# Plain output columns moved to the middle, low rank matmuls 512 columns wide, base weight loaded by block

## The diff under test

The plain columns are moved from the first 96 to the middle 96 (464 to 559), so each half of 512 columns is one block of 464 and 48 plain columns. A block's product is written to 464 columns of its bank, at the start (left block) or at column 48 (right block). `lora_b` is 512 columns wide and covers a half; `lora_b_plain` is gone. VectorE adds the plain bank's base part before the low rank adds instead of after them, and the four last adds of an element are 512 wide. Tile 0 is stored after its last wide add. The base weight's two column blocks are loaded by four transfers (one per block, all four k rows) in place of eight (one per k row, both column blocks).

```diff
-    PLAIN, N1, N2 = slice(0, NP), slice(NP, NP + NH), slice(NP + NH, D)
+    DH = D // 2
+    HALF = NP // 2
+    N1, PLAIN, N2 = slice(0, NH), slice(NH, NH + NP), slice(NH + NP, D)
+    H1, H2 = slice(0, DH), slice(DH, D)
+    AT1, AT2 = slice(0, NH), slice(HALF, DH)
...
-            def load_upper(j):
-                sp.dma_start(hi_raw[:, j, T4:T3 + 1, :], base_t[:, j, NP:D].rearrange("p (s n) -> p s n", n=NH)).then_inc(upper_in, 16)
-            def load_lower(j):
-                sp.dma_start(st_raw[:, j, T4:T3 + 1, :], base_t[:, j + KH, NP:D].rearrange("p (s n) -> p s n", n=NH)).then_inc(lower_in, 16)
+            def load_block(dst, half, cols, landed):
+                sp.dma_start(dst, base_t[:, half * KH:(half + 1) * KH, cols]).then_inc(landed, 16)
...
+            load_block(hi_raw[:, :, T4, :], 0, N1, r00_in)
+            load_block(hi_raw[:, :, T3, :], 0, N2, r01_in)
+            load_block(st_raw[:, :, T4, :], 1, N1, r10_in)
+            load_block(st_raw[:, :, T3, :], 1, N2, r11_in)
...
             def store_element(b, last=False):
-                sp.wait_ge(pl_added, b + 1)
+                sp.wait_ge(z_added, z_adds(b, 2))
                 store(b, 0, slice(0, D))
                 if last:
                     sp.wait_ge(v_added, b + 1)
-                    store(b, 1, N2)
-                    store(b, 1, PLAIN)
+                    store(b, 1, H2)
                 sp.wait_ge(x_added, x_adds(b, 4))
-                store(b, 1, N1 if last else slice(0, D))
+                store(b, 1, H1 if last else slice(0, D))
...
             def add_plain(b):
-                dve.wait_ge(pl_ps_done, 2 * b + 2)
+                dve.wait_ge(ar_done, 2 * b + 2)
...
             # VectorE, end of stage2 (the first element's adds change in the same way)
+                add_plain(b)
+                dve.wait_ge(pl_added, b + 1)
                 dve.wait_ge(w_ps_done, b + 1)
-                add(0, N1, w_ps[:, 0:NH]).then_inc(w_added, 1)
+                add(0, H1, w_ps[:, 0:DH]).then_inc(w_added, 1)
-                add(0, N2, z_ps[:, 0:NH]).then_inc(z_added, 1)
+                add(0, H2, z_ps[:, 0:DH]).then_inc(z_added, 1)
-                add(1, N2, v_ps[:, 0:NH]).then_inc(v_added, 1)
-                add_plain(b)
+                add(1, H2, v_ps[:, 0:DH]).then_inc(v_added, 1)
-                add(1, N1, x_ps[:, 0:NH]).then_inc(x_added, 1)
+                add(1, H1, x_ps[:, 0:DH]).then_inc(x_added, 1)
...
-            def product(ps, y_block, block_of, begins=True):
-                dst = ps[:, 0:NH]
+            def product(ps, y_block, block_of, begins=True, at=AT1):
+                dst = ps[:, at]
...
-            def lora_b(t, dst, cols, begins=False):
+            def lora_b(t, ps, cols, begins=False):
+                dst = ps[:, 0:DH]
...
-                lora_b(0, w_ps[:, 0:NH], N1).then_inc(w_ps_done, 1)
-                lora_b(0, z_ps[:, 0:NH], N2).then_inc(z_ps_done, 1)
-                lora_b(1, v_ps[:, 0:NH], N2, begins=True).then_inc(v_ps_done, 1)
-                for t in range(NT):
-                    lora_b_plain(t).then_inc(pl_ps_done, 1)
+                lora_b(0, w_ps, H1).then_inc(w_ps_done, 1)
+                lora_b(0, z_ps, H2).then_inc(z_ps_done, 1)
+                lora_b(1, v_ps, H2, begins=True).then_inc(v_ps_done, 1)
...
-                lora_b(1, x_ps[:, 0:NH], N1).then_inc(x_ps_done, 1)
+                lora_b(1, x_ps, H1).then_inc(x_ps_done, 1)
```

More of the change, by code:

```diff
@@ L51, in adaln_ffn_kernel @@
     PL = AR + NP
-    PLAIN, N1, N2 = slice(0, NP), slice(NP, NP + NH), slice(NP + NH, D)
-    assert 2 * PL <= 512 and NH <= 512 and OC == 2 * KH and NT == 2 and NB >= 4
+    DH = D // 2
[3 more added lines that the diff above has]
+    AT1, AT2 = slice(0, NH), slice(HALF, DH)
+    assert 2 * PL <= 512 and DH <= 512 and OC == 2 * KH and NT == 2 and NB >= 4
     ORDER = [o for j in range(KH) for o in (j, j + KH)]
@@ L165, in adaln_ffn_kernel @@
         pl_in = [sem(f"pl_in{h}") for h in range(2)]
-        upper_in = sem("upper_in")
-        lower_in = sem("lower_in")
+        r00_in = sem("r00_in")
+        r01_in = sem("r01_in")
+        r10_in = sem("r10_in")
+        r11_in = sem("r11_in")
         b_in = sem("b_in")
@@ L224, in adaln_ffn_kernel @@
         v_ps_done = sem("v_ps_done")
-        pl_ps_done = sem("pl_ps_done")
         x_added = sem("x_added")
@@ L365, in _ @@
             sp.wait_ge(stored[0], 16 * (NB - 1))
-            sp.wait_ge(stored[1], 16 * (NB + 1))
+            sp.wait_ge(stored[1], 16 * NB)
         @block.scalar
@@ L475, in _ @@
                 if c == 6:
-                    act.wait_ge(upper_in, 16 * KH)
+                    act.wait_ge(r00_in, 16)
                     act.wait_ge(w_lo_done, split(0, OC - 1))
                     block_hi(B00, hi_raw[:, :, T4, :])
-            act.wait_ge(lower_in, 16 * KH)
+            act.wait_ge(r10_in, 16)
             block_hi(B10, st_raw[:, :, T4, :])
@@ L483, in _ @@
             ar_part(0)
+            act.wait_ge(r11_in, 16)
             block_hi(B11, st_raw[:, :, T3, :])
@@ L632, in stage2 @@
                 dve.wait_ge(x_ps_done, x_adds(b, 1))
-                add(0, N1, x_ps[:, 0:NH]).then_inc(x_added, 1)
+                add(0, N1, x_ps[:, AT1]).then_inc(x_added, 1)
                 routing_gates(b)
                 dve.wait_ge(z_ps_done, z_adds(b, 1))
-                add(1, N2, z_ps[:, 0:NH]).then_inc(z_added, 1)
+                add(1, N2, z_ps[:, AT2]).then_inc(z_added, 1)
                 if second:
@@ L641, in stage2 @@
                 dve.wait_ge(x_ps_done, x_adds(b, 2))
-                add(0, N2, x_ps[:, 0:NH]).then_inc(x_added, 1)
+                add(0, N2, x_ps[:, AT1]).then_inc(x_added, 1)
                 make_hwt_lo(b)
@@ L650, in stage2 @@
                 dve.wait_ge(z_added, z_adds(b, 1))
-                add(1, N2, x_ps[:, 0:NH]).then_inc(x_added, 1)
+                add(1, N2, x_ps[:, AT1]).then_inc(x_added, 1)
                 if second:
@@ L700, in block_sum_1 @@
             def block_sum_1():
-                dve.wait_ge(upper_in, 16 * KH)
+                dve.wait_ge(r00_in, 16)
+                dve.wait_ge(r01_in, 16)
                 nc.vector.tensor_tensor(r_t1, r01, r00, ALU.subtract).then_inc(t_done, 1)
             def block_sum_2():
-                dve.wait_ge(lower_in, 16 * KH)
+                dve.wait_ge(r11_in, 16)
                 dve.wait_ge(t_done, 1)
@@ L788, in _ @@
             dve.wait_ge(p1_done, 1)
-            add(0, N2, w_ps[:, 0:NH]).then_inc(p1_added, 1)
+            add(0, N2, w_ps[:, AT1]).then_inc(p1_added, 1)
             t1_lo()
@@ L792, in _ @@
             dve.wait_ge(p1_done, 2)
-            add(1, N2, x_ps[:, 0:NH]).then_inc(p1_added, 1)
+            add(1, N2, x_ps[:, AT1]).then_inc(p1_added, 1)
             routing_gates(0)
@@ L808, in _ @@
             dve.wait_ge(res_biased, 2)
+            add_plain(0)
+            dve.wait_ge(pl_added, 1)
             dve.wait_ge(w_ps_done, 1)
-            add(0, N1, w_ps[:, 0:NH]).then_inc(w_added, 1)
+            add(0, H1, w_ps[:, 0:DH]).then_inc(w_added, 1)
             dve.wait_ge(z_ps_done, 1)
-            add(0, N2, z_ps[:, 0:NH]).then_inc(z_added, 1)
+            add(0, H2, z_ps[:, 0:DH]).then_inc(z_added, 1)
             dve.wait_ge(x_ps_done, 1)
-            add(1, N1, x_ps[:, 0:NH]).then_inc(x_added, 1)
-            add_plain(0)
+            add(1, H1, x_ps[:, 0:DH]).then_inc(x_added, 1)
             dve.wait_ge(v_ps_done, 1)
-            add(1, N2, v_ps[:, 0:NH]).then_inc(v_added, 1)
+            add(1, H2, v_ps[:, 0:DH]).then_inc(v_added, 1)
             element(1)
@@ L882, in lora_b @@
                 return nc.tensor.matmul(dst, hwt_lo[:, t, :], b_hi[:, cols], start=False, stop=True, skip_group_check=skip)
[L884 to L887, removed]
             def transposes():
@@ L907, in first_stage2 @@
                 pe.wait_ge(t_lo_done, 1)
-                product(z_ps, y_block(0, 0), T1)
+                product(z_ps, y_block(0, 0), T1, at=AT2)
                 pe.wait_ge(hw_done, 1)
@@ L911, in first_stage2 @@
                 pe.wait_ge(blocks_lo_done, 3)
-                product(z_ps, y_block(1, 0), B11, begins=False)
+                product(z_ps, y_block(1, 0), B11, begins=False, at=AT2)
                 pe.wait_ge(b_lo_done, 1)
                 pe.wait_ge(hwt_lo_done, 1)
-                lora_b(0, w_ps[:, 0:NH], N1).then_inc(w_ps_done, 1)
-                lora_b(0, z_ps[:, 0:NH], N2).then_inc(z_ps_done, 1)
-                lora_b(1, x_ps[:, 0:NH], N1).then_inc(x_ps_done, 1)
-                for t in range(NT):
-                    lora_b_plain(t).then_inc(pl_ps_done, 1)
-                product(v_ps, y_block(0, 1), T1)
-                product(v_ps, y_block(1, 1), B11, begins=False)
-                lora_b(1, v_ps[:, 0:NH], N2).then_inc(v_ps_done, 1)
+                lora_b(0, w_ps, H1).then_inc(w_ps_done, 1)
+                lora_b(0, z_ps, H2).then_inc(z_ps_done, 1)
```

(18 more changed lines are left out.)

## What the kernel has to compute

```python
w = L0_cond_weight[itok_B_3_7]                       # adapter of each of 8 elements, 1024 x 1024
h_in = jnp.einsum('bsi,boi->bso', x, w)              # stage 1: y, 256 x 1024 per element
base_out = jnp.einsum('btd,od->bto', h_in, base_W) + base_b
logits = jnp.einsum('btd,nd->btn', h_in, router_W) + router_b     # 15 columns
probs = softmax(logits); topk_p, topk_i = top_k(probs, 8)         # gates per expert
h = jnp.einsum('btd,erd->bter', h_in, A)             # 8 experts x rank 16 = 128 columns
lora = jnp.einsum('bter,eor->bto', h * gate[..., None], B) * 2.0
out = x + base_out + lora                            # x is 8 x 256 x 1024, float32
```

## Where the time went without the edit

| what | before |
| --- | --- |
| device time, median of 3 | 406.31 us |
| span of the profiled execution | 403.3 us |
| PE busy | 396.7 us (98%), 2134 matmuls |
| DVE busy | 305.1 us (76%), 564 |
| ACT busy | 157.4 us (39%), 223 |
| chain that ended last, by engine | PE 83%, DVE 10%, DMA 3%, ACT 2% |
| granted TensorE clock | full (2.4 GHz) in every slice |

### One profiled run, no edit

How to read it: one execution, slowest core, us unless ns; L and a number is a source line. 1 busy time by engine, 2 the same in 40 slices (tenths; PEclk the granted TensorE clock), 3 DMA queues, 4 the chain that set the end, 5 groups by cost and what they waited for, 6 DMA issues and landing times.

```text
span 403.3 us, 6036 instructions
## 1 busy us (share of the span) xinstructions
PE 396.7 (98%) x2134; PEld 351.6 (87%) x2134; DVE 305.1 (76%) x564; ACT 157.4 (39%) x223; POOL 2.0 (0%) x10
## 2 busy tenths in 40 slices
PE   7999999999999999999999999999999999999996
PEld 6889888888888888889888888888888888888885
DVE  2769999879968984788658886589856899467763
ACT  3567333663145411554025630365304642144300
POOL 0000001000000000000000000000000000000000
PEclk9999999999999999999999999999999999999999
DMA  8999006730277305563056510675025830454002
GB/s 301 400 398 396 24 0 243 281 104 2 104 249 271 104 0 208 170 247 104 0 215 242 203 68 13 255 266 192 2 91 221 297 119 0 158 205 160 2 0 104
DMA packets 24877, 64.71 MB, mean 160 GB/s; under 512 B 3618, under 2 KB 11042, under 8 KB 24866
## 3 DMA queue, kind: packets, MB, share of 16 engines
q1 hardware_dynamic: 24290, 62.48, 42.5%
q0 software_dynamic: 288, 1.05, 0.8%
q10 hardware_dynamic: 288, 1.05, 0.8%
HBM read 56.18 MB, written 8.39 MB: 160 GB/s over the span
## 4 chain that ended last, share of the span: by engine, by line
PE 83%; DVE 10%; DMA 3%; ACT 2%; issue 1%; SPq 0%; DVEq 0%; ACTq 0%
PE y_ps L831 24%; PE y_ps L833 12%; PE x_ps L866 6%; PE x_ps L867 6%; PE x_ps L868 6%; PE pl_ps L856 6%; PE s_ps L866 5%; PE s_ps L867 5%; PE s_ps L868 5%; PE pl_ps L857 3%; DMA w_raw<-in_wT 2%; DVE w_lo L507 2%; PE y_ps L844 2%; DVE res L616 1%; PE s_ps L881 1%
## 5 line engine op out<-in xcount | busy, mean ns | idle before, releaser
L831 PE MATMUL y_ps<-x_split,w_hi 128*128 128x512 f32 x496 | 173.2, 393 | 0.2 <-DVE y_sum L525 0.2
L833 PE MATMUL y_ps<-x_split,w_lo 128*128 128x256 f32 x496 | 138.7, 280 | 0.0
L831 PEld LDWEIGHTS y_ps<-x_split,w_hi 128*128 128x128 f32 x496 | 92.8, 187 | 21.4 <-DVE w_lo L507 0.5
L833 PEld LDWEIGHTS y_ps<-x_split,w_lo 128*128 128x128 f32 x496 | 93.6, 189 | 0.2
L384 ACT CAST w_hi<-w_raw 128x1024 fp32r<-128x1024 f32 x58 | 60.9, 1051 | 74.1 <-DMA w_raw<-in_wT 73.7
L507 DVE TENSOR_TENSOR w_lo<-w_raw,w_hi 128x1024 fp32r<-128x1024 f32 x58 | 70.9, 1224 | 18.9 <-ACT w_hi L384 17.2
L376 ACT COPY y_sum<-y_ps 128x256 f32<-128x256 f32 x62 | 23.1, 373 | 63.1 <-PE y_ps L833 63.1
L856 PE MATMUL pl_ps<-pl_split,y_hi 128*128 128x480 f32 x128 | 42.8, 383 | 0.3 <-DVE y_lo L529 0.3
L616 DVE TENSOR_TENSOR res<-x_ps,res 128x464 f32<-128x464 f32 x30 | 19.2, 639 | 25.8 <-PE x_ps L882 13.9
L525 DVE TENSOR_TENSOR y_sum<-y_ps,y_sum 128x256 f32<-128x256 f32 x62 | 26.1, 421 | 16.2 <-ACT y_sum L376 15.8
L857 PE MATMUL pl_ps<-pl_split,y_lo 128*128 128x240 f32 x128 | 34.9, 273 | 0.0
(11 more groups left out here) (115 smaller groups left out, 547.0 us busy)
## 6 DMA issues: line engine op xcount, KB each, us to landing
w_raw<-in_wT SPq DMA_DIRECT2D x60, 512.0 KB, 3.4
res<-in_x SPq DMA_DIRECT2D x16, 512.0 KB, 4.8
x_raw<-in_xT SPq DMA_DIRECT2D x14, 512.0 KB, 4.8
out<-res SPq DMA_DIRECT2D x13, 512.0 KB, 3.2
early_raw<-in_wT SPq DMA_DIRECT2D x4, 512.0 KB, 8.4
hi_raw<-in_base_t SPq DMA_DIRECT2D x4, 464.0 KB, 8.1
st_raw<-in_base_t SPq DMA_DIRECT2D x4, 464.0 KB, 9.8
x_raw<-in_xT ACTq DMA_DIRECT2D x2, 512.0 KB, 4.3
```

Of the source, the lines that this page charges most:

```text
L831: nc.tensor.matmul(y_ps[:, c % 2, :], w_hi[:, s, k, :], x_split[:, k, :, :].rearrange("p s t -> p (s t)"), start=(k == 0), stop=False)
L833: mm = nc.tensor.matmul(y_ps[:, c % 2, 0:T], w_lo[:, s, k, :], x_split[:, k, 0, :], start=False, stop=(k == KC - 1))
```

## Forecast, written ahead of the run

TensorE, busy 98% of the span, was taken as the bound. Seven elements, each 0.2 us shorter, give 1.4 us; the first costs 0.2 us on VectorE: 1.2 us less, 405.1 us, range 403.3 to 406.9 us.

## On the chip

Run time stayed within half a per cent, down by 0.46%.

The changed kernel takes 404.01 us (median of 7 runs, 403.41 to 404.47) where the kernel before took 405.80 us beside it (median of 7, 404.75 to 406.68). The ratio is 0.9954, with a 95% interval of 0.9937 to 0.9971: a gain of 0.5%, at least 0.3%.

The account below looks back on a forecast made before the run.

Parts of the forecast that it names:

- Four small low rank matmuls, removed, cost 0.45 us of an element.: TensorE's low rank part: the four small plain matmuls, between starts at 53.60 and 54.26 us, cost 0.45 us.
- Twelve widened matmuls cost 0.25 us.: TensorE's low rank part: twelve matmuls per element go from 464 to 512 wide, 0.02 us each, adding about 0.25 us.
- the net: TensorE's stream per element, small matmuls removed against twelve widened: 0.2 us shorter, 1.6 us over eight elements.
- The first element gives nothing and costs 0.2 us, held by VectorE.: From 50 to 71 us TensorE waits for VectorE; four adds of 512 columns cost about 0.2 us more there.
- The plain adds only change places: VectorE's adds in the first element: moving the plain adds adds no time; only the wider adds do, about 0.2 us.
- in later elements the wider adds lie in idle time: VectorE after the first element: the wider adds fall in its idle time, so seven elements still give 1.4 us.
- The loads by block do not matter.: Base weight loads: shorter runs, but ahead of use; the first lower half split is at 32.80 us, behind other ScalarE work.
- The feared way to a slower kernel: Block loads land after ScalarE's turn, VectorE's chain grows 2 to 3 us: 408.5 us; chance of over 0.5% slower 0.11.
- of which it named 0.05: End of the kernel: the last add is 0.05 us longer, and the store after it is as before.

Follow-up runs that it names:

- second comparison: The changed kernel itself, run again beside the kernel before on another chip: 403.49 us, ratio 0.9964 (0.9951 to 0.9978).

## Looking back

### Why the prediction was right, and where it was short

The main cause is TensorE's shorter stream: each of the eight elements (numbered 0 to 7) needs 0.24 us less of it, in a kernel where TensorE is busy 98% of the span. Elements 3 to 7 give 1.2 us by it. In elements 0 to 2, 0.1 to 0.3 us of gain can be traced to the change, and it arrives only because the store of tile 0 moved ahead as well. Measured are 1.8 us less (405.80 to 404.01 us, ratio 0.9937 to 0.9971) and, in a second comparison, 1.3 us less (404.80 to 403.49 us, ratio 0.9951 to 0.9978); 1.2 us was forecast. Of the difference between the forecast 405.1 us and the measured 404.01 us, 0.5 us is the base: the forecast started from 406.31 us, and the kernel before took 405.80 us beside the changed one.

- **Four small low rank matmuls, removed, cost 0.45 us of an element.** Right. With them taken out of the kernel before, its steady elements fell from 48.34 to 47.90 us, 0.44 us. Their cost is not their columns: two are 192 and two 96 wide, and at the pace of a 464 wide matmul (0.21 us) these 576 columns would be 0.26 us. The weight loads in this place stand 0.11 us apart, and four times 0.11 is 0.44. The timeline of the weight loads (PEld) of the kernel before:

```profile
396.39 0.19 PEld L887 LDWEIGHTS pl_ps<-b_split,hwt_lo 128*128 128x128 f32 x1
396.50 0.19 PEld L886 LDWEIGHTS pl_ps<-b_split,hwt_hi 128*128 128x128 f32 x1
396.61 0.19 PEld L887 LDWEIGHTS pl_ps<-b_split,hwt_lo 128*128 128x128 f32 x1
396.73 0.19 PEld L866 LDWEIGHTS x_ps<-st_hi,y_hi 128*128 128x128 f32 x1
396.84 0.19 PEld L867 LDWEIGHTS x_ps<-st_lo,y_hi 128*128 128x128 f32 x1
```

  The Trainium skill ("TensorE: Matmul & The Clock Gate", section "LDWEIGHTS (loading the stationary operand)") gives a weight load its columns divided by 1.2 in ns, by which 128 columns are an estimated 107 ns; this trace agrees with its 0.11 us.
- **Twelve widened matmuls cost 0.25 us.** Right in kind, a quarter too large: with them 464 wide in the changed kernel the steady elements fell from 48.10 to 47.90 us, 0.20 us. The prediction took 0.02 us for each from starts that are rounded to 0.01 us; over a run of nine in these two kernels the distance is 2.06 us against 1.91 us, 0.017 each. So the net is 0.24 us of an element, not 0.20, which is 0.2 us more over elements 3 to 7.
- **The first element gives nothing and costs 0.2 us, held by VectorE.** Right in kind, 0.1 us too small. VectorE's late chain, from its first low rank or plain add to the matmul that waits for it in element 1, grew from 11.42 to 11.75 us, 0.33 us; four adds take 2.49 us at 512 columns and took 1.65 + 0.56 us at 464. From that matmul to the start of element 2 the time fell from 37.94 to 37.68 us, TensorE's 0.24 us again. Elements 0 and 1 together took 95.07 and 94.96 us against 95.00 us before, where the forecast had no change. The kernel without the small matmuls shows how firmly VectorE holds the start: TensorE had 1.3 us less to do in elements 0 to 2, and they took 144.31 us against 144.06.
- **"The plain adds only change places", and in later elements the wider adds lie in idle time.** This step failed, and its two halves cancelled: that the number survived it is luck. At the end of element 1 VectorE is still late. SyncE stores tile 0 of that element only after its adds, 1.40 us after the start of element 2 in the kernel before, where in a steady element this store leaves 2.1 us ahead of the next element's start. The adapter loads of element 2 stand behind this store in SyncE's program. With the plain adds done first, the store waits for two plain and two wide adds and not for three narrow and two plain ones. So it still left 1.35 us after the start of element 2, although VectorE's adds had grown. With that one wait moved behind one more add the kernel took 0.7 us more (404.20 against 403.49 us side by side), and element 2 took 48.98 us against 48.30. With the plain adds behind the wide ones and the store behind both, the store left 2.02 us after that start, and the kernel took 404.67 us, a ratio of 0.9991. The early store thus does not speed up element 2; it keeps the wider adds from costing 0.7 us or more there.
- **The loads by block do not matter.** Right: made alone in the kernel before they gave a ratio of 1.0002 (0.9992 to 1.0013). The feared way to a slower kernel, loads so late that VectorE's chain grows by 2 to 3 us, did not come.

In the profiles elements 0 to 2 are 0.6 to 0.9 us shorter after the change, and the forecast had 0.2 us. Their stages show how much of this is the change (us; stage 1 of element 0 from its first split matmul; stage 2 begins with the first matmul on the plain columns):

| kernel | 0, stage 1 | 0, stage 2 | 1, stage 1 | 1, stage 2 | 2, stage 1 | 2, stage 2 |
| --- | --- | --- | --- | --- | --- | --- |
| before | 16.83 | 28.61 | 22.99 | 26.57 | 22.36 | 26.70 |
| before, block loads changed alone | 17.03 | 28.63 | 23.26 | 26.59 | 22.47 | 26.16 |
| changed | 16.83 | 28.39 | 23.56 | 26.29 | 22.46 | 25.92 |
| changed, run again | 16.72 | 28.38 | 23.55 | 26.31 | 22.39 | 25.91 |
| changed, tile 0 stored late | 17.03 | 28.40 | 23.35 | 26.41 | 23.06 | 25.92 |
| changed, add order back | 17.15 | 28.40 | 23.71 | 26.37 | 23.27 | 25.92 |

In the changed kernel every stage 2 is 0.2 to 0.3 us shorter, which is TensorE's stream; only the 26.70 us do not fit, which hold the wait behind one slow adapter transfer. Against that stand the 0.3 to 0.6 us by which stage 1 of element 1 grew. With the shorter of the two values of the schedule before in each column, an estimate of that schedule without such late transfers, it needs 143.52 us for elements 0 to 2, and the changed kernel's 143.45 and 143.26 us are 0.1 to 0.3 us less, about the forecast's 0.2. The other 0.5 to 0.6 us lie in late places that differ between the two profiles of the schedule before. Whether the kernel before meets them more often than the changed one, or whether two profiles of each had it so by chance, is not shown.

So the change itself accounts for 1.2 us in elements 3 to 7, of which the forecast missed 0.2 us, and 0.1 to 0.3 us in elements 0 to 2; 0.17 us after the last matmul's start go the other way, of which it named 0.05. That is 1.1 to 1.3 us, within the interval of the second comparison (0.9 to 2.0 us) and at the lower end of the first (1.2 to 2.6 us). Why the first adapter transfer of the changed kernel's profile landed 1.07 us later stays open.

### What to carry to other kernels

Price small matmuls by the distance of the starts around them and not by their columns: here four of them cost 0.44 us, four times the pace of the weight loads, where their columns would have been 0.26 us, and 48 more columns on each of twelve large ones (0.20 us) replaced them. Where VectorE closes each round of work, look which store waits for its last add and what the same queue issues behind that store: here that wait placed one add later cost 0.7 us, more than half of the 1.2 us that the shorter stream of the bound engine gave. Before a gain of some tenths of a microsecond is put down to a cause, compare it stage by stage with a second profile of the same schedule: two of them differed by up to 0.5 us in one stage. A gain on TensorE is counted only for the elements in which TensorE, and not VectorE's backlog, sets the pace.

### What the runs showed of the hardware that was not expected

- With the four small matmuls taken out of the kernel before, the first three elements gave back all of their 3 x 0.44 us, although the waits listed for PE behind VectorE rose only from 0.7 to 1.1 us in the whole run. The length of whole elements shows what the list of waits does not.
- The first adapter transfer, issued at 2.89 us with only one small load before it, landed after 4.5 us in one execution and after 5.6 us in another, with the same transfers issued behind it up to then. This alone is 0.3% of the span, nearly as much as the change gives in elements 3 to 7.
- More and shorter DMA packets (13026 under 2 KB instead of 11042) for the same 64.71 MB changed the time by less than 0.2%.
- After the first store at the end of element 1 the next adapter load left 3.7 to 3.8 us later in all eight profiles, although the pair of stores took 0.9 us in some and 1.5 us in others. Why is open.
